# A 15-tap convolution computed as plain taps in place of three even and odd sub-filters

## The diff under test

The three sub-filters give way to 15 plain taps. Each tap multiplies all 363 columns and accumulates in one PSUM bank, four taps for each of conv0a, conv0b and conv1a and three for conv1b. ScalarE copies the finished bank; the additions of VectorE and GpSimd that the sub-filters needed, and the summed weights, are gone. The first load brings four taps instead of eight. The window stage no longer waits for the convolution. ORDER is another list throughout, with other places for the filling groups and 19 of them instead of 14; of both lists only the first part stands here.

```diff
@@ -65,8 +65,6 @@
 BEHIND = (0, 1, 0, 0)
 TURN = (1, 1, 2, 3)
 EARLY = 8
-HALF = TT // 2 + 1
-XS = TT // 2 + TAPS - 1
 A_BANKS = ((0, 1), (2, 3), (0, 1), (0, 1))
 B_BANKS = ((4, 5, 6), (2, 3, 7), (2, 3, 7), (2, 3, 7))
 UP_BANKS = tuple([(4, 5)[k % 2] for k in range(32)] + [(4, 5)[k % 2] for k in range(EARLY)]
@@ -75,30 +73,30 @@
 DOWN_BANKS = ((6,), (6,), (6,), (6, 7))
 
 ORDER = """
-    A0.sq S.band A0.conv0a A0.conv0b A0.conv1a A0.conv1b A0.win A0.combine S.k0 A1.sq A1.conv0a A0.norm0 A1.conv0b
-    A0.t1 S.w0 A1.conv1a A0.proj A1.conv1b A0.sc0 A1.win A0.sc1 A0.sc2 A1.combine A1.norm0 S.b0 A1.k1 A0.exp S.k1
-    S.k2 A0.values S.k3 A1.t1 A1.proj A0.pv A1.sc0 A1.sc1 A1.sc2 A0.v A0.norm1 A1.exp A1.values A0.k2 S.k6 S.k7 S.k8
-    A2.sq A0.t2 A1.pv A0.router A1.v A1.norm1 A0.up0 A0.up1 S.b1 A0.ffn_down A1.k2 A0.rank A1.t2 S.b2 A0.fback
-    A1.router A2.conv0a A0.norm2 S.b3 A1.up0 B0.t3 A1.up1 A1.rank A1.ffn_down A1.fback A1.norm2 B0.dx0 B0.dx1
-    B0.usum S.w1 S.w2 A2.conv0b A2.conv1a A2.conv1b B0.denoms B0.carry0 B1.t3 A2.win B0.carry1 S.w3 A2.combine
-    B1.dx0 A2.norm0 B1.dx1 B0.gram0 S.w4 S.w5 B1.usum A2.t1 B0.gram1 A2.proj A2.sc0 B1.denoms A2.sc1 B1.carry0
-    B1.carry1 A2.sc2 S.w6 S.w7 B0.linear A3.sq B1.gram0 B0.norm4 B1.gram1 A2.exp A2.values B1.linear B0.t4 A2.pv
-    B0.dy0 B1.norm4 B0.dy1 A2.v B1.t4 B0.embed B1.dy0 A2.norm1 B0.eback B1.dy1 A2.k2 A2.t2 A2.router B0.norm5
-    B1.embed B1.eback B0.twice6 A2.up0 B0.x5 A2.up1 A2.rank B0.split B0.k5 A2.ffn_down A2.fback B0.t5 B0.logits
-    A3.conv0a B1.norm5 B1.twice6 B0.ex B0.gate B1.x5 B1.split A3.conv0b A3.conv1a A2.norm2 B0.gT A3.conv1b B1.t5
-    B0.gA B1.logits B0.gB B0.gC B1.ex X0.0 B1.gate S.j1 A3.win A3.combine A3.norm0 X0.1 B1.gT S.j3 B1.gA X0.2 B1.gB
-    Y0.0 B1.gC X0.3 B2.t3 Z0.0 X0.4 B2.dx0 B2.dx1 X0.5 A3.t1 B2.usum Y0.1 A3.proj X0.6 A3.sc0 X0.7 Z0.1 B2.denoms
-    X0.8 A3.sc1 B2.carry0 Y0.2 A3.sc2 A3.exp B2.carry1 B2.gram0 B2.gram1 A3.values Z0.2 B2.linear B2.norm4 A3.pv
...
+    A0.sq A1.sq A0.conv0a S.band A0.conv0b A0.conv1a A0.conv1b A0.win A0.combine A0.norm0 A1.conv0a A1.conv0b
+    A1.conv1a A0.k1 A0.t1 A0.proj A1.conv1b A1.win S.b0 A0.sc0 A0.sc1 A0.sc2 S.w0 A0.exp S.k0 A1.combine A1.norm0
+    A1.t1 A0.values A1.proj A0.pv A1.sc0 A1.sc1 S.k2 S.k4 A1.sc2 A1.exp A0.v A0.norm1 A0.k2 S.b1 S.b2 S.b3 A0.t2
+    A1.values S.k5 A1.pv A0.router A1.v A1.norm1 A0.up0 A0.up1 A1.k2 A1.t2 S.k6 S.k7 A0.ffn_down A0.rank A1.router
+    A0.fback A2.sq A1.up0 A0.norm2 A1.up1 A1.rank A2.conv0a A1.ffn_down B0.t3 S.k10 A1.fback B0.dx0 A1.norm2 S.w1
+    S.w2 B0.dx1 A2.conv0b B0.usum A2.conv1a A2.conv1b A2.win S.w3 B0.denoms B1.t3 B0.carry0 A2.combine B1.dx0 B1.dx1
+    B0.carry1 S.w4 S.w5 A2.norm0 B0.gram0 B1.usum A2.t1 B0.gram1 A2.proj A2.sc0 B1.denoms S.w6 A2.sc1 B1.carry0 S.w7
+    B1.carry1 A2.sc2 B0.linear B1.gram0 A3.sq A2.exp B0.norm4 B0.k4 B1.gram1 B0.t4 A2.values B1.linear A2.pv B0.dy0
+    B1.norm4 B1.k4 B0.dy1 A2.v B1.t4 B0.embed B1.dy0 B1.dy1 A2.norm1 A2.k2 B0.eback A2.t2 A2.router B1.embed
+    B0.norm5 A2.up0 B1.eback B0.twice6 B0.x5 A2.up1 A2.rank B0.split A2.ffn_down A2.fback B1.norm5 B0.k5 B0.t5
+    B0.logits B1.twice6 B1.x5 B1.split B1.k5 A2.k3 B0.ex A3.conv0a A3.conv0b B1.t5 A2.norm2 B0.gate A3.conv1a
+    B1.logits B1.ex B0.gT B1.gate A3.conv1b B0.gA A3.win B0.gB B1.gT B0.gC A3.combine B1.gA B1.gB B1.gC X0.0 B2.t3
+    S.j0 A3.norm0 A3.k1 X0.1 X0.2 B2.dx0 B2.dx1 Z0.0 X0.3 A3.t1 Y0.0 B2.usum X0.4 A3.proj X0.5 Y0.1 Z0.1 X0.6 A3.sc0
+    X0.7 Y0.2 Z0.2 B2.denoms A3.sc1 X0.8 A3.sc2 A3.exp B2.carry0 B2.carry1 Y0.3 X0.9 Z0.3 B2.gram0 B2.gram1
...
 """.split()
 
 
@@ -142,7 +140,6 @@
 
 
         wqk = sb("wqk", [128, D])
-        hs = sb("hs", [128, TAPS, D])
 
 
         w1s = sb("w1s", [128, 2, EXP, H], f32r)
@@ -155,7 +152,7 @@
 
 
         LN = (0, 1, 2, 4, 5, 6)
-        XT, CS, PR, HT, GD, WB = G * XC, TT + 2 * HALF, Q * TT, G * HC * TT, G * 2 * TT, G * T
+        XT, CS, PR, HT, GD, WB = G * XC, TT, Q * TT, G * HC * TT, G * 2 * TT, G * T
         HID = 2 * G * HC * TT
         hid_room = sb("hid_room", [128, HID])
         gate_room = [sb(f"gate_room{n}", [128, EXP * TT]) for n in range(2)]
@@ -189,10 +186,8 @@
             v["hx"] = token_tiles(put("hx", Q * D)) if n == 1 else v["vv"]
             v["xT"] = put("xT", XT).rearrange("p (h t) -> p h t", h=G)
             v["xnat"] = put("xnat", G * XJ * CIN)[0:XP].rearrange("p (h j c) -> p h j c", h=G, j=XJ)
-            cs_ab = put("cs", CS)
-            v["cs"], v["ab"] = cs_ab[:, 0:TT], cs_ab[:, TT:CS]
+            v["cs"] = put("cs", CS)
             v["probs"] = token_tiles(put("probs", PR), TT)
-            v["xs"] = v["room"]["probs"].rearrange("p (q t) -> p q t", t=TT)[:, 1:1 + G, 0:XS]
             v["wB"] = put("wB", WB)[0:TP].rearrange("p (h t) -> p h t", h=G)
             v["hT"] = put("hT", HT).rearrange("p (h c t) -> p h c t", h=G, c=HC)
             v["xnT"] = v["x2T"] = put("xnT", TT)
@@ -262,7 +257,7 @@
         pack_in, out_st = [sem(f"pack_in{n}") for n in range(len(widths))], sem("out_st")
         conv_in = [sem(f"conv_in{k}") for k in range(2)]
 
-        band_set, warm_set, hs_set = sem("band_set"), sem("warm_set"), sem("hs_set")
+        band_set, warm_set = sem("band_set"), sem("warm_set")
         cst_set, wqk_mm, wqk_set, w1g_set, w1hi_set, w1s_set, spread_set, b1f_mm, b1f_set = (sem(n) for n in (
             "cst_set", "wqk_mm", "wqk_set", "w1g_set", "w1hi_set", "w1s_set", "spread_set", "b1f_mm", "b1f_set"))
 
@@ -271,16 +266,16 @@
             "usum", "denT", "carry", "gram", "a", "t4", "dy", "e", "eb", "t5", "lg", "gT", "gB", "w1", "y", "out")}
 
         ac = {n: sem("act_" + n) for n in (
-            "sq", "ab", "xnT", "gq", "exp", "attT", "fyT", "vstT", "x2T", "hT", "vT", "u", "us", "naT", "x5T", "x5hi", "ex", "gsT",
+            "sq", "cs", "xnT", "gq", "exp", "attT", "fyT", "vstT", "x2T", "hT", "vT", "u", "us", "naT", "x5T", "x5hi", "ex", "gsT",
             "gB", "hid")}
 
         ve_s = {n: sem("dve_" + n) for n in (
-            "cs", "wn", "res0", "sc", "nmax", "rsum", "vv", "res1", "wB", "wcol", "rank", "mw", "fy",
+            "wn", "res0", "sc", "nmax", "rsum", "vv", "res1", "wB", "wcol", "rank", "mw", "fy",
             "res2", "var3", "den", "guard", "crow",
             "z", "rt", "epsd", "w6", "rws", "sqs", "gd", "yT", "res3", "x5", "x5lo", "lg", "lsub", "gate", "gsplit", "prod", "out")}
 
         po = {n: sem("pool_" + n) for n in (
-            "xs", "wr", "scale", "hx", "again3", "unagain", "lnsc", "lnvr", "keep", "acc")}
+            "wr", "scale", "hx", "again3", "unagain", "lnsc", "lnvr", "keep", "acc")}
         ln_st = {n: sem(f"ln_st{n}") for n in LN}
         ln_mv = {n: sem(f"ln_mv{n}") for n in LN}
         ln_ve = {n: sem(f"ln_ve{n}") for n in LN}
@@ -338,8 +333,7 @@
         def _(sp):
             def load_xT(pair):
                 if pair >= 2:
-                    sp.wait_ge(pe["conv"], G * (pair - 1) if pair == 2 else G * pair)
-                    sp.wait_ge(po["xs"], pair - 1 if pair == 2 else pair)
+                    sp.wait_ge(pe["conv"], pair - 1 if pair == 2 else pair)
                 issue_xT(sp, pair)
 
             def load_xnat(pair):
@@ -354,8 +348,8 @@
                     sp.dma_start(out[lo:hi, pair * Q:(pair + 1) * Q, :], outb[lo:hi, :, :]).then_inc(out_st, 16)
 
             cw = 2 * TAPS * D
-            sp.dma_start(pack_sb[0][:, 0:cw // 2], packs[0][:, 0:cw // 2]).then_inc(conv_in[0], 16)
-            sp.dma_start(pack_sb[0][:, cw // 2:cw], packs[0][:, cw // 2:cw]).then_inc(conv_in[1], 16)
+            sp.dma_start(pack_sb[0][:, 0:cw // 4], packs[0][:, 0:cw // 4]).then_inc(conv_in[0], 16)
+            sp.dma_start(pack_sb[0][:, cw // 4:cw], packs[0][:, cw // 4:cw]).then_inc(conv_in[1], 16)
             load_xnat(0)
             sp.dma_start(pack_sb[0][:, cw:], packs[0][:, cw:]).then_inc(pack_in[0], 16)
             load_xnat(1)
@@ -427,7 +421,7 @@
                         last = mm(dst[rows_of(h), 0:TT], w[:, c, :], src[:, h, c, :], start=(c == 0), stop=(c == HC - 1))
                 return last
 
-            def conv_even_and_odd(part, pair):
+            def conv(part, pair):
 
                 bank, xT = a_bank(pair)[0], AL[AHEAD[pair]]["xT"]
                 if part == 0:
@@ -437,27 +431,13 @@
                         te.wait_ge(ve_s["fy"], 1 if pair == 2 else pair)
                         te.wait_ge(ac["fyT"], 1 if pair == 2 else pair)
                     te.wait_ge(xT_in[AHEAD[pair]], 32 * TURN[pair])
-                at_col = HALF * part
-                for k in range(part, KW, 2):
-                    if k == 8 and pair == 0:
-                        te.wait_ge(conv_in[1], 16)
+                if part == 1 and pair == 0:
+                    te.wait_ge(conv_in[1], 16)
+                for k in range(4 * part, min(4 * part + 4, KW)):
                     for h in range(G):
-                        last = mm(bank[rows_of(h), at_col:at_col + HALF], conv_w[:, D * k:D * (k + 1)],
```

(81 more changed lines are left out.)

## What the kernel has to compute

```python
# inputs (8, 375, 128), kernel (15, 128, 64); EPS = 1e-07
def _L0_tok_ref(inputs, kernel, scale, bias):
    dot = jax.lax.conv_general_dilated(inputs, kernel, window_strides=(1,), padding='VALID',
                                       dimension_numbers=('NWC', 'WIO', 'NWC'))
    k = kernel.shape[0]
    sq = jnp.sum(inputs * inputs, axis=-1)
    cs = jnp.cumsum(jnp.pad(sq, ((0, 0), (1, 0))), axis=1)
    win = cs[:, k:] - cs[:, :-k]
    norm_x = jnp.sqrt(win + EPS)[..., None]
    return scale * (dot / norm_x) + bias

h = _L0_tok_ref(x, ...)                       # (8, 361, 64)
h = h + _L0_attn_ref(_layernorm(h), ...)      # softmax attention
h = h + _L0_ffn_ref(_layernorm(h), ...)       # the half of the tokens with the largest router weight
h = h + _L1_attn_ref(_layernorm(h), ...)      # a recurrence over tokens
h = h + _L1_ffn_ref(_layernorm(h), ...)       # 8 experts, the top 2 of each token
```

## The kernel as it stood

| what | value |
|---|---|
| time, median of 3 runs | 342.73 us (341.5 to 344.0) |
| profiled execution: time, span | 341.34 us, 339.5 us |
| mean granted TensorE clock | 0.939 of full speed |
| TensorE matmul busy | 299.6 us (88%), 1786 records |
| VectorE busy | 213.9 us (63%), 817 |
| ScalarE busy | 156.0 us (46%), 365 |
| GpSimd busy | 111.4 us (33%), 133 |
| the chain that ended last | PE 54%, DVE 27%, issue 9%, POOL 6%, ACT 3% |

### Its profile

One profiled execution on the slowest core, in us unless ns is written; L12 is line 12 of the kernel. 1 busy time (PEld: TensorE's weight loads), 2 busy tenths in 40 slices (PEclk: granted clock), 3 DMA queues, 4 the chain that ended last, 5 costly groups with the idle time before them and its releaser, 6 DMA issues.

```text
span 339.5 us, 5358 instructions
## 1 busy us (share of the span) xinstructions
PE 299.6 (88%) x1786; PEld 194.3 (57%) x1786; DVE 213.9 (63%) x817; ACT 156.0 (46%) x365; POOL 111.4 (33%) x133
## 2 busy tenths in 40 slices
PE   8978778787797999659899999988999999998994
PEld 5865445453654785327585557534655675655661
DVE  0165365897989758999653596799724853845222
ACT  2522336214125302322548663385887224669671
POOL 2151102341764513344412022553420331462222
PEclk9999788979979589996959999999999999999999
DMA  8970000000300000000000000000000000000000
GB/s 261 385 282 4 0 0 0 2 1 2 90 1 3 1 2 0 1 0 2 1 0 3 0 0 2 0 3 0 22 2 1 1 2 22 2 0 0 24 1 24
DMA packets 3404, 9.72 MB, mean 29 GB/s; under 512 B 600, under 2 KB 2108, under 8 KB 3120
## 3 DMA queue, kind: packets, MB, share of 16 engines
q1 hardware_dynamic: 2800, 8.61, 7.2%
q10 hardware_dynamic: 576, 0.77, 0.8%
HBM read 8.63 MB, written 0.74 MB: 28 GB/s over the span
## 4 chain that ended last, share of the span: by engine, by line
PE 54%; DVE 27%; issue 9%; POOL 6%; ACT 3%; POOLq 0%; DVEq 0%; ACTq 0%
PE PS L713 10%; PE PS L730 8%; PE PS L445 5%; PE PS L421 4%; POOL roots L1337 4%; PE PS L628 3%; DVE stats L948 3%; PE PS L615 3%; PE PS L458 2%; PE PS L691 2%; PE PS L508 2%; PE PS L427 2%; DVE probs L1095 2%; PE PS L518 2%; DVE u L1164 2%
## 5 line engine op out<-in xcount | busy, mean ns | idle before, releaser
L909 ACT ACTIVATE hid_room<-PS,b1f 128x363 f32<-128x363 f32 x128 | 62.7, 566 | 40.4 <-PE PS L713 27.0
L1337 POOL TENSOR_TENSOR roots<-roots,mhalf 121x6 f32<-121x6 f32 x24 | 35.0, 1458 | 86.4 <-DVE roots L963 61.2
L713 PE MATMUL PS<-x5T,w1s 128*128 128x364 f32 x256 | 56.1, 355 | 2.3 <-ACT hid_room L909 1.6
L713 PEld LDWEIGHTS PS<-x5T,w1s 128*128 128x128 f32 x256 | 41.7, 193 | 18.6 <-issue 9.1
L1433 POOL TENSOR_TENSOR pack<-pack 128x363 f32<-128x363 f32 x28 | 23.6, 844 | 68.8 <-DVE pack L1285 68.8
L730 PE MATMUL PS<-hid_room,pack 128*64 128x363 f32 x256 | 45.3, 478 | 0.0
L1285 DVE SCALAR_TENSOR_TENSOR pack<-PS,pack,gate_room 128x363 f32<-128x363 f32 x32 | 19.0, 592 | 32.9 <-PE PS L730 29.6
L730 PEld LDWEIGHTS PS<-hid_room,pack 128*64 128x64 f32 x256 | 16.3, 136 | 17.9 <-issue 13.7
L445 PE MATMUL PS<-xT,pack 128*64 128x182 f32 x180 | 18.8, 373 | 3.1 <-DVE res L1106 3.1
L445 PEld LDWEIGHTS PS<-xT,pack 128*64 128x64 f32 x180 | 14.8, 159 | 7.3 <-DVE res L1106 3.7
L615 PE MATMUL PS<-u 128*121 128x363 f32 (+2 forms) x72 | 15.9, 372 | 0.3 <-DVE u L1164 0.2
(11 more groups left out here) (242 smaller groups left out, 564.6 us busy)
## 6 DMA issues: line engine op xcount, KB each, us to landing
pack<-in_pack SPq DMA_DIRECT2D x1, 2036.0 KB, 13.4
pack<-in_pack SPq DMA_DIRECT2D x1, 1556.0 KB, 17.1
xnat<-in_x_nat SPq DMA_DIRECT2D x3, 336.0 KB
xT<-in_x_T SPq DMA_DIRECT2D x4, 189.0 KB, 5.8
pack<-in_pack SPq DMA_DIRECT2D x1, 703.0 KB, 9.0
out_dram<-outb SPq DMA_DIRECT2D x4, 168.0 KB
pack<-in_pack SPq DMA_DIRECT2D x1, 609.0 KB, 7.2
pack<-in_pack SPq DMA_DIRECT2D x2, 256.0 KB, 3.9
```

The lines of the kernel that those rows point to most:

```text
L713: last = mm(PS[bank][:, 0:TW], w1s[:, part, e, 128 * c:128 * (c + 1)], x5T[pair % 2][:, h, :], start=(part == 0), stop=(part == 1))
L909: act(hid[:, e % 2, h, c, :], PS[UP_BANKS[HC * UNITS * pair + k]][:, 0:TT], ACT.Gelu, bias=b1f[:, HC * e + c:HC * e + c + 1]).then_inc(ac[ ...
L1337: P.tensor_tensor(s["rstd"][:, :], s["ve"][:, :], mhalf[0:TP, :], ALU.pow).then_inc(ln_rs[n], 1)
```

## A guess before measuring

TensorE was taken to bound the second half, a chain between VectorE, GpSimd and TensorE the first. Pair terms of +2, -0.5, -1.5 and +2.5 us gave +2.5, less 1 for TensorE: 342.7 + 1.5, about 344 us, between 336.5 and 352.

## On the chip

The edit cost 4.8% of the run time.

The changed kernel takes 359.46 us (358.21 to 360.01) against 343.06 us before: 1.0478 times the time, 95% interval 1.0429 to 1.0527. That is 16.4 us slower, outside the predicted range (336.5 to 352).

A forecast was written before the change was run, and what follows sets the result against it.

The forecast's parts named there:

- the five more filling groups: New order's extra filling matmuls, forecast to fall mostly into idle time; 1 us was taken off for a less idle TensorE.
- faster clocked TensorE between 90 and 170 us: Less idle, faster clocked TensorE in that stretch under the new order, forecast to take 1 us off the time.
- 2.5 us forecast: Sum of the four pairs' convolution terms on the path, before 1 us was taken off for TensorE.
- First pair, "about +2 us": First pair's convolution: it is the chain itself, so the plain taps were to add about 2 us.
- the two rates that the forecast used: Speeds taken for one pair's 60 records of 363 columns: 9.2 us by 181-column records, 10.3 us by other 363-column records.
- Second pair, "about -0.5 us": Second pair's convolution: the new order puts three quarters of it under the first pair's normalisation, about 0.5 us gained.
- Third pair, "about -1.5 us": Third pair, where VectorE is the chain: two removed operations of 0.81 and 0.70 us were to save about 1.5 us.
- Fourth pair, "about +2.5 us": Fourth pair's convolution, in the chain with TensorE busy 16.50 of 20 us: nothing hides an addition, about 2.5 us lost.
- The rival named for a faster end: Order fills idle TensorE time of the first 170 us, VectorE savings count: about 338 us; 0.27 for any faster end.

## Looking back

### Why the prediction was wrong

**The main cause is what the new list does with its filling matmuls (work that nothing reads, put where TensorE would be idle), not the convolution.** With the plain taps and the new list the kernel took 359.5 us. The same kernel without a single filling group took 350.4 us. With the plain taps and the old list, whose fillings stand elsewhere, it took 344.6 us, and 358.2 us once those were taken out. So 14 groups in the old places gain 13.6 us, and 19 groups in the new places lose 9.1 us (12.4 and 7.9 us if reckoned by the ratios to the kernel before). The mere number is not the cause, as three more groups in a gap of the new list made it faster. Nor is the new sequence of working stages: without fillings it is 7.8 us faster than the old one, though part of that may be the clock, of which it was granted 0.903 against 0.881.

**How a filling group gains and how it loses.** The list fixes what TensorE meets next, so a filling group can hold back real work that is ready. In the changed kernel one group of 1.4 us at 36.36 us stands between the first pair's last scores and the second pair's next matmul; without it that matmul follows the scores at once. In the changed kernel ten stretches of filling matmuls, 12.2 us together, lie in the chain that sets the end. That alone does not price them, as the plain taps with the old list have 7.1 us in their chain and gain. What a group can gain is the clock: the old list's groups raise the mean granted clock from 0.881 to 0.940, and with the new list's it is 0.899, against 0.903 without them. In the changed kernel TensorE stood idle for 5.53 us until 43.95 us. The clock had fallen before that (three filling records at 36.36 us took 1.42 us, and 0.62 at 129.86), it was 0.50 from 40 to 50 us, the lower of the two levels (1.2 GHz), and 12 records behind the gap took 3.50 us. With three groups put into that gap TensorE idled 0.49 us before the same transpose, the 12 records took 1.85 us, and the whole kernel fell by 2.5 us to 356.9. The new list leaves this gap empty and puts the group of 1.4 us right in front of it, where TensorE had work to do. The Trainium skill's page "TensorE: Matmul & The Clock Gate" (section "HAM oscillation — how this bites in real kernels") says that a matmul engine left waiting is throttled again, so that its next work starts cold; by that, filling the gap should about halve the time behind it, and the trace agrees for the work behind the gap: 3.50 us against 1.85.

**The step that failed: the five more filling groups "should mostly fall into idle time", and 1 us was taken off for them.** The prediction counted groups, took the new list as neutral, and counted on a faster clocked TensorE between 90 and 170 us. There the granted clock went from 0.86 to 0.87 and TensorE's busy time from 67.7 to 68.7 us of 80; over the first 90 us the clock fell from 0.94 to 0.89. Instead of gaining 1 us, the list as a whole cost 14.8 us (359.5 against 344.6): its own fillings cost 9.1, the old list's gain of 13.6 was given up, and the sequence gave 7.8 back.

**The convolution was sized well in sum, 2.5 us forecast and 2.3 us measured (344.6 against 342.3 us, ratio 1.0068, interval 1.0022 to 1.0114), but by terms that missed in both directions, so the agreement is luck.**

- First pair, "about +2 us": right for the convolution itself. It takes 9.38 us from its first to its last record; the three sub-filters took 7.57 (from 5.82 to 13.39 us), so +1.8. The price of a record lay between the two rates that the forecast used: 9.38 us for 60 is 156 ns.
- Second pair, "about -0.5 us" by the new order: wrong. From the first pair's first transpose to the second pair's it took 14.7 us before and 18.0 us after (16.7 without fillings, and 16.5 with the plain taps and the old list). Between the first pair's projection and its first scores TensorE has the last 12 convolution records (2.06 us), the window (1.11 us) and a set-up (0.61 us), where before it had only 16 records of 1.45 us. With the old list 1.5 us came back right behind, which no term had: the second pair's projection and the 12 records after it took 2.68 us against 4.23 before, at a clock of 1.00 against 0.84 (40 to 50 us).
- Third pair, "about -1.5 us": wrong with the old list. VectorE's two additions, 0.81 and 0.70 us, left the chain, but 44 convolution records of 6.71 us came into it there, and up to the root for the window the kernel lost 0.1 us more instead of gaining 1.5. In the changed kernel too nothing was gained: from the first pair's second transpose to the third pair's probabilities times values it took 74.1 us against 73.9.
- Fourth pair, "about +2.5 us": too high. From the gates of the first pair to the first expert matmul it took 18.2 us before and 19.0 us with the plain taps and the old list, +0.8.

**The rival named for a faster end** (the order fills TensorE's idle time of the first 170 us, 338 us) did not come, and its premise was not met. In these 170 us TensorE was busy for 142.2 us against 140.4 before, the 5.53 us gap stayed open, and the granted clock fell from 0.91 to 0.88.

**Which convolution is faster depends on the list.** With the new list the sub-filters took 363.1 us and the plain taps 359.5; with the old list the plain taps are the slower ones by 2.3 us.

**What stays open.** Which of the 19 groups cost most, and how much of it by holding work back, was not tried one by one; only one of the empty gaps was filled, for 2.5 us. The loss is spread, as the kernels with the new list up to a cut showed (348.2, 352.4 and 354.5 us for longer and longer new parts). Nor was it tried what the new sequence would take with fillings in its own gaps. Moving three weight preparations off GpSimd's path in front of the third pair's window brought its root forward by 2.2 us and the end not at all (359.8 us); what waits there instead is open.

### What to carry to other kernels

When a change brings a new order, price the order apart from the arithmetic: run the new code with the old order, and both orders without their filling work, before arguing about instructions. Here a filling group paid in a gap that was idle without it, where it ended about when the next real work was ready, and where the work behind it then ran at the higher clock. Look at each place for the idle time before the next working group and for the time of the working records behind it, with the fillings and without them. Filling records in the chain that sets the end do not tell by themselves: the kernel that gained had them too. Work taken off one engine gains nothing where the longer work of another then ends the same wait.

### What was not expected of the hardware

How much idle gaps cost through the clock. With the plain taps and the old list, taking out 42 filling records moved the mean granted clock of the profiled executions from 0.949 to 0.881 and the time from 344.6 to 358.2 us, although those records were 14.4 us of TensorE's busy time. And a gap's price shows behind it: the same 12 records took 1.85 us after a filled gap, and 2.92 to 3.50 us after 4.58 to 5.53 us of idleness. It can reach far: with the fillings out, the stretch from the first expert matmul to the end took 175.0 us instead of 168.8, though only six of the 42 records stood in it.
